# State-space stage: split products, the bias on TensorE, the norm applied after the projection, the series on GpSimd

## What was changed

- The normalised input is stored as a high part (ScalarE copies it to the type float32r) and a low part (VectorE subtracts). The weights of the convolution, of B and C and of z are split likewise, once, on GpSimd. A product is then three float32r products: high·high, high·low, low·high. The step sizes stay one fp32 product of the whole input.
- The bias of the convolution enters as one more product, with three bf16 parts; ScalarE's Silu reads the sum straight from PSUM.
- The gated norm's inverse deviation multiplies the projection's result instead of y: four transposes spread it over the partitions, ScalarE applies the gate, VectorE multiplies and adds.
- Of the softplus, VectorE keeps the absolute value, the maximum, the sum and the reciprocal; the series runs on GpSimd in 20 small instructions.
- Masks and copies of the products of C and B are taken for both sequences at once, and some of VectorE's steps change places.

```diff
+def split_weights(nc, ch, parts, whole):
+
+    high, low = parts
+    ch.link(nc.gpsimd.tensor_copy(high[:], whole))
+    ch.link(nc.gpsimd.tensor_tensor(low[:], whole, high[:].bitcast(F32), ALU.subtract))
...
+                pe.wait_ge(yr_done, i + 1)
+                for t in range(TILES):
+                    last = nc.tensor.transpose(ps_ycol[:, t * P:(t + 1) * P], bc(yr[:, t:t + 1], [P, P]), k.ident[:])
+                last.then_inc(yr_spread, 1)
...
                 if t < 2:
-                    pe.wait_ge(xb_done, 2 * i + t + 1)
+                    pe.wait_ge(xsilu_done, 2 * i + t + 1)
...
+                pe.wait_ge(low_done, n)
 
                 for t in range(TILES):
+                    to = ps_x[t // 2][:, (t % 2) * DIN:(t % 2 + 1) * DIN]
                     for j in range(DCONV):
-                        last = nc.tensor.matmul(ps_x[t // 2][:, (t % 2) * DIN:(t % 2 + 1) * DIN], window(t, j),
-                                                k.wconv[:, j, 0:DIN], start=(j == 0), stop=(j == DCONV - 1))
+                        for a, w in PARTS:
+                            nc.tensor.matmul(to, window(a, t, j), k.wconv[w][:, j, 0:DIN],
+                                             start=(j == 0 and a == 0 and w == 0), stop=False)
+                    last = nc.tensor.matmul(to, k.thirty2[:], k.convb_parts[:], start=False, stop=True)
...
                 for c, ps in enumerate((ps_b, ps_c)):
-                    nc.tensor.matmul(two(ps[:]), k.wxbc[:, DIN + c * P:DIN + (c + 1) * P], hpad[:, :, DCONV - 1:],
-                                     start=True, stop=True).then_inc(bc_ready, 1)
+                    for a, w in PARTS:
+                        last = nc.tensor.matmul(two(ps), k.wbcp[w][:, c * P:(c + 1) * P], inner(a),
+                                                start=(a == 0 and w == 0), stop=(a == 1))
+                    last.then_inc(bc_ready, 1)
...
+                if not first:
+                    pe.wait_ge(gated_done, i)
...
-                    last = nc.tensor.matmul(ps_z[t // 2][:, (t % 2) * DIN:(t % 2 + 1) * DIN], window(t, DCONV - 1),
-                                            k.wz[:], start=True, stop=True)
+                    for a, w in PARTS:
+                        last = nc.tensor.matmul(ps_z[t // 2][:, (t % 2) * DIN:(t % 2 + 1) * DIN],
+                                                window(a, t, DCONV - 1), k.wzp[w][:],
+                                                start=(a == 0 and w == 0), stop=(a == 1))
...
+            def high_part(i):
+                act.wait_ge(hn_ready, i + 1)
+                nc.scalar.copy(inner(0), two(hn[:])).then_inc(high_done, 1)
+
+            def gate(i):
+
+                act.wait_ge(out_ready, i + 1)
+                for b in range(2):
+                    cols = slice(b * T, (b + 1) * T)
+                    last = nc.scalar.activation(gated[:, cols], ps_out[:, cols], ACT.Copy,
+                                                scale=k.mod[:, 1, 2, ds(2 * i + b, 1)])
+                last.then_inc(gated_done, 1)
...
+                if not first:
+                    gate(i - 1)
...
-                    act.wait_ge(xb_done, 2 * i + (b + 1))
-                    v = xs[:, 2 * b:2 * b + 2, :]
-                    last = nc.scalar.activation(v, v, ACT.Silu)
-                last.then_inc(xsilu_done, 1)
+                    act.wait_ge(x_ready, 2 * i + (b + 1))
+                    nc.scalar.activation(xs[:, 2 * b:2 * b + 2, :].rearrange("p t f -> p (t f)"), ps_x[b][:],
+                                         ACT.Silu).then_inc(xsilu_done, 1)
...
+                if more:
+                    high_part(n)
...
+                pool.wait_ge(r_done, n)
+                link(nc.gpsimd.tensor_tensor(ratio[:], ratio[:], expo[:], ALU.mult))
+                link(nc.gpsimd.tensor_tensor(ratio2[:], ratio[:], ratio[:], ALU.mult))
+                link(nc.gpsimd.tensor_tensor(twice[:], ratio[:], ratio[:], ALU.add))
+                link(nc.gpsimd.tensor_tensor(poly[:], ratio2[:], coef(0), ALU.mult))
+                for m in range(1, len(SERIES)):
+                    if m > 1:
+                        link(nc.gpsimd.tensor_tensor(poly[:], poly[:], ratio2[:], ALU.mult))
+                    link(nc.gpsimd.tensor_tensor(poly[:], poly[:], coef(m), ALU.add))
+                link(nc.gpsimd.tensor_tensor(poly[:], poly[:], twice[:], ALU.mult))
+                link(nc.gpsimd.tensor_tensor(dt[:], poly[:], dtx[:], ALU.add))
+                nc.gpsimd.tensor_tensor(adt[:], dt[:], bc(k.negA[:].unsqueeze(1), [P, TILES, H]), ALU.mult
...
+            def low_part(i):
+                dve.wait_ge(high_done, i + 1)
+                nc.vector.tensor_tensor(inner(1), two(hn[:]), inner(0).bitcast(F32), ALU.subtract).then_inc(low_done, 1)
...
+            def from_start_scaled(n):
+                dve.wait_ge(yoff_ready, n)
+                for b in range(2):
+                    last = nc.vector.tensor_tensor(yoff[:, b, :].rearrange("p (h q) -> p h q", q=Q),
+                                                   ps_yoff[:, b * DIN:(b + 1) * DIN].rearrange("p (h q) -> p h q", q=Q),
+                                                   wide(from_start[:, 2 * b + 1, :], Q), ALU.mult)
+                return last
...
-                dve.wait_ge(out_ready, i + 1)
-                gated_add(i, ps_out).then_inc(x_done, 1)
-
-            def normalise_y(i):
+                dve.wait_ge(gated_done, i + 1)
+                dve.wait_ge(yr_spread, i + 1)
+                x = k.xT[:, ds(i * GROUP, GROUP)]
+                link(nc.vector.tensor_tensor(t1[:], gated[:], ps_ycol[:], ALU.mult))
+                nc.vector.tensor_tensor(x, x, t1[:], ALU.add).then_inc(x_done, 1)
+
+            def deviation_y(i):
                 dve.wait_ge(ystd_done, i + 1)
-                link(nc.vector.reciprocal(yr[:], ystd[:]))
-                for t in range(TILES):
-                    last = nc.vector.tensor_scalar(y[:, t, :], y[:, t, :], yr[:, t:t + 1], None, ALU.mult)
-                last.then_inc(yn_done, 1)
+                nc.vector.reciprocal(yr[:], ystd[:]).then_inc(yr_done, 1)
...
-                link(nc.vector.reciprocal(ratio[:], ratio[:]))
-                link(nc.vector.tensor_tensor(ratio[:], ratio[:], expo[:], ALU.mult))
-                link(nc.vector.tensor_tensor(ratio2[:], ratio[:], ratio[:], ALU.mult))
-                link(nc.vector.tensor_scalar(poly[:], ratio2[:], 1.0 / 15, None, ALU.mult))
-                for m in (13, 11, 9, 7, 5, 3):
-                    link(nc.vector.scalar_tensor_tensor(poly[:], poly[:], 1.0 / m, ratio2[:], ALU.add, ALU.mult))
-                link(nc.vector.scalar_tensor_tensor(poly[:], poly[:], 1.0, ratio[:], ALU.add, ALU.mult))
-                link(nc.vector.tensor_scalar(dtx[:], dtx[:], 0.0, None, ALU.max))
-                link(nc.vector.scalar_tensor_tensor(dt[:], poly[:], 2.0, dtx[:], ALU.mult, ALU.add))
-                nc.vector.tensor_tensor(adt[:], dt[:], bc(k.negA[:].unsqueeze(1), [P, TILES, H]), ALU.mult
-                                        ).then_inc(adt_ready, 1)
+                nc.vector.reciprocal(ratio[:], ratio[:]).then_inc(r_done, 1)
                 if more:
                     norm_inverse_dve(nc, dve, ln, n + 1)
-                for b in range(2):
-                    dve.wait_ge(x_ready, 2 * i + (b + 1))
-                    nc.vector.tensor_tensor(xs[:, 2 * b:2 * b + 2, :], ps_x[b][:].rearrange("p (t f) -> p t f", f=DIN),
-                                            bc(k.convb_x[:].unsqueeze(1), [P, 2, DIN]), ALU.add).then_inc(xb_done, 1)
-                    if b == 0:
-                        if more:
-                            norm_divide_dve(nc, dve, ln, n + 1, ps_spread[:])
-                        if not first:
-                            normalise_y(i - 1)
+                    norm_divide_dve(nc, dve, ln, n + 1, ps_spread[:])
+                if not first:
+                    deviation_y(i - 1)
...
+                dve.wait_ge(g_ready, 2 * n)
+                nc.vector.tensor_copy(gcross[:], p23[:, :, P:T]).then_inc(gcross_done, 1)
+                within = p23[:, :, 0:2 * T].rearrange("p b (e l) -> p b e l", e=2)[:, :, :, 0:P]
...
-                                            bc(gdiag[:, t, :].unsqueeze(1), [P, H, P]), ALU.mult).then_inc(mix_done, 1)
-                dve.wait_ge(yoff_ready, n)
-                for b in range(2):
-                    last = nc.vector.tensor_tensor(yoff[:, b, :].rearrange("p (h q) -> p h q", q=Q),
-                                                   ps_yoff[:, b * DIN:(b + 1) * DIN].rearrange("p (h q) -> p h q", q=Q),
-                                                   wide(from_start[:, 2 * b + 1, :], Q), ALU.mult)
-                link(last)
...
+                if more:
+                    low_part(n)
+                    time_step_size(n)
```

(143 more changed lines are left out.)

17 lines of the change are left out of this document (8 added, 9 removed).

## The computation

```python
h = rmsnorm(q, norm_pre_w)
zxbcdt = h @ W_zxbcdt.T
z, xBC = zxbcdt[..., :256], zxbcdt[..., 256:768]
dt = softplus(zxbcdt[..., -4:] + dt_bias)
xp = pad(xBC, 3 rows ahead)
conv_out = conv_b + sum(xp[:, k:k+T, :] * conv_w[:, k] for k in range(4))
x, Bm, Cm = split(silu(conv_out), [256, 384])
y = ssd(x, dt, -exp(A_log), Bm, Cm) + D_param * x   # decayed, causal products of C, B and x
y = rmsnorm(y * silu(z), norm_gated_w)
out = y @ W_out.T + q
```

## Baseline

| what | value |
|---|---|
| time, median of 3 runs | 2469.12 us (2469.06 to 2469.53) |
| profiled execution: its own time, its span | 2470.5 us, 2468.5 us |
| busy over the span | PE 2019.9 us, DVE 1723.3, ACT 1054.0, POOL 366.4 |
| busy in 366 us of the stage (1708 to 2074 us) | PE 332.4 us, DVE 299.6, ACT 206.3, POOL 72.2 |
| granted TensorE clock in that stretch | 1.00 |
| start of one group's masked steps to the next | 33.0 us |

### Its profile

The page is one execution under the profiler, slowest core; times in us unless marked ns, Lnnn a source line. Parts: engine busy times, 40 slices in busy tenths (PEclk is TensorE's granted clock), DMA queues, the critical chain, the costliest instruction groups (busy, mean ns, idle before and its releaser), DMA issues. The chain is left out here.

```text
span 2468.5 us, 42305 instructions
## 1 busy us (share of the span) xinstructions
PE 2019.9 (82%) x13635; PEld 1302.3 (53%) x13635; DVE 1723.3 (70%) x3642; ACT 1054.0 (43%) x2055; POOL 366.4 (15%) x385
## 2 busy tenths in 40 slices
PE   4766788887886899999999999889989988476665
PEld 2433555555554465665566565566666666244333
DVE  5654666666664676677667666587888887488987
ACT  2433444444443333433443332365555555244442
POOL 0320000000006400000000000122122112144443
PEclk9997999999997999999999999899999999678887
DMA  6662222222210000000000000000000000011110
GB/s 203 177 182 78 65 63 60 60 60 64 63 44 1 0 1 1 0 0 0 0 0 0 0 0 0 1 0 0 0 0 0 0 0 1 25 39 42 38 38 21
DMA packets 113072, 81.97 MB, mean 33 GB/s; under 512 B 14248, under 2 KB 105632, under 8 KB 112384
## 3 DMA queue, kind: packets, MB, share of 16 engines
q1 hardware_dynamic: 109144, 75.09, 10.3%
q10 hardware_dynamic: 3880, 6.28, 0.7%
HBM read 49.83 MB, written 27.30 MB: 31 GB/s over the span
## 5 line engine op out<-in xcount | busy, mean ns | idle before, releaser
L1141 ACT ACTIVATE b_act_g<-b_g 128x512 f32<-128x512 f32 x272 | 162.4, 597 | 445.5 <-PE b_c L1072 408.8
L1216 DVE TENSOR_TENSOR b_gu<-b_act_g,b_u 128x512 f32<-128x512 f32 x256 | 176.0, 688 | 220.8 <-ACT b_act_g L1141 209.3
L901 DVE TENSOR_REDUCE a_negmax<-a_s 128x4 f32<-128x1024 f32 (+1 forms) x192 | 234.6, 1222 | 92.6 <-PE a_s L719 92.6
L863 ACT ACTIVATE a_prob<-a_t 128x512 f32<-128x512 f32 x384 | 208.4, 595 | 194.0 <-PE a_t L745 194.0
L1079 PE MATMUL b_out<-b_hid,wd 128*128 128x512 f32 x544 | 279.1, 594 | 8.9 <-DVE xT L1228 8.9
L1564 POOL TENSOR_TENSOR c_adtu<-upto,c_adt 128x512 f32<-128x512 f32 x64 | 64.7, 1041 | 971.5 <-DVE c_adt L1643 971.5
L1068 PE MATMUL b_g<-b_hlow,b_wghigh 128*128 128x512 f32 x272 | 184.0, 676 | 10.8 <-POOL b_wulow L1108 9.9
L1222 DVE TENSOR_TENSOR b_hid<-b_gu,b_c 128x512 f32<-128x512 f32 x256 | 175.8, 687 | 10.9
L739 PE MATMUL a_t<-a_mT,selm 64*128 64x256 bf16 (+1 forms) x1024 | 100.5, 246 | 44.5 <-ACT a_prob L863 44.5
L1399 PE MATMUL c_p<-wconv,c_hpad 128*128 128x256 f32 x512 | 122.2, 388 | 0.0
L1079 PEld LDWEIGHTS b_out<-b_hid,wd 128*128 128x128 f32 x544 | 105.5, 196 | 21.4 <-DVE b_hid L1222 11.1
(11 more groups left out here) (331 smaller groups left out, 4488.9 us busy)
## 6 DMA issues: line engine op xcount, KB each, us to landing
parts_q<-a_partq SPq DMA_DIRECT2D x128, 128.0 KB, 2.3
a_qst<-parts_q SPq DMA_DIRECT2D x128, 128.0 KB
a_kst<-parts_k SPq DMA_DIRECT2D x256, 48.0 KB
parts_k<-a_partk SPq DMA_DIRECT2D x48, 128.0 KB, 2.3
a_kst<-parts_k SPq DMA_DIRECT2D x128, 32.0 KB
d_xg<-xT SPq DMA_DIRECT2D x16, 256.0 KB, 2.3
d_mod<-modrows SPq DMA_DIRECT2D x16, 256.0 KB, 3.2
out<-xT SPq DMA_DIRECT2D x16, 256.0 KB, 2.0
```

Source lines behind the costliest of these rows:

```text
L863: nc.scalar.activation(out, src, ACT.Exp, scale=float(HD) ** -0.5).then_inc(exp_done, 1)
L901: nc.vector.tensor_reduce(out, src, X, ALU.max, negate=True).then_inc(max_done, 1)
L1141: nc.scalar.activation(act_g[:, (p + s) % 2, :], ps_g[(p + s) % 2][:], ACT.Silu).then_inc(silu_done, 1)
L1216: link(nc.vector.tensor_tensor(gu[:, (p + s) % 2, :], act_g[:, (p + s) % 2, :], ps_u[(p + s) % 2][:], ALU.mult))
```

## Timing with the edit

The edit cost 4.6% of the run time.

The changed kernel takes 2585.85 us (median of 4 runs, 2573.93 to 2589.33) against 2469.09 us before: a ratio of 1.0464 (95% interval 1.0430 to 1.0498), 117 us slower. The profiled execution has a span of 2584.5 us.

A forecast was written before the change was run, and what follows sets the result against it. The prediction took TensorE to bound the state-space stage: savings of 2.0 us a group against new waits summed to +1.7 us, times 16 about +28 us, giving 2497 us, range 2466 to 2522.

The forecast's parts named there:

- The direction: Whole kernel: slower, with chance 0.71, against faster 0.20 and within 0.2% 0.09.
- a new 2.7 us here: State-space stage: the two masked-step products wait for ScalarE's Silu, about +2.7 us a group.
- 1.2 us there: Third mask: VectorE first waits for and scales the cross-chunk product, so TensorE loses about +1.2 us a group.
- their sum, +28 us: State-space stage: -2.0 + 2.7 - 0.45 + 0.25 + 1.2 = +1.7 us a group, times 16.
- TensorE sets the pace: State-space stage: TensorE busy 30.15 of 33.0 us, VectorE 27.1; VectorE's lost work pays only where TensorE waits for it.
- the two old waits for y and C that go: TensorE, per group: 1.03 us for the scaled y before its transposes, and 0.45 us for C, are saved.
- the decay's extra delay: State-space stage: the gate projection behind the masked steps delays the decays by some 0.25 us more a group.
- a one-pass product of 256 columns: Convolution on TensorE: 52 of these at an estimated 0.13 us each, 6.7 us a group.
- the old convolution's pass: Convolution before the change: two-pass products at 0.236 us each, 32 of them, 7.5 us a group.
- 0.8 us saved by the sum: Convolution on TensorE: 6.7 us a group instead of 7.5 with one-pass products.
- The forecast's way to a gain: State-space stage: products every 0.107 us and an earlier Silu give about -0.6 us a group, 2459 us; faster had 0.20.

## Looking back

### Why the prediction was wrong

The prediction was 2497 us, in a range of 2466 to 2522 us; the kernel took 2585.9 us. The direction was right and the size was about a quarter of the truth.

**The main cause of the measured outcome** is that two new waits of TensorE let its clock fall to half rate for a third of each group of 512 tokens. The changed order makes TensorE wait 2.58 us for ScalarE's Silu of x ahead of the masked steps, and 1.57 us for VectorE's third mask, because VectorE now first scales the cross-chunk product (what the first tile of a sequence passes to the second). With only these two waits filled by spare products, the changed kernel took 2499.1 us instead of 2585.9, and the granted clock of the stage was 1.00 instead of 0.83. With two such waits (3.1 and 1.6 us) put into the old kernel and its fp32 products kept, it took 2587.8 us instead of 2469.6, at a clock of 0.88 instead of 0.99; about half of that is the waits' own length. By the filled kernel, then, the clock is 87 of the 117 us that the change cost, and 30 us are the waits' own length less the savings.

**The step that failed** is the one that priced each wait by its own length: a new 2.7 us here, 1.2 us there, and every product at full clock. The other terms held roughly: their sum, +28 us, answers to the 30 us that remain when the clock is held up. The other 87 us were no term in it at all. In the trace after, decayed products of the same shape take 1.89 us for 16 at full clock and 3.68 us at half clock, and the clock stays low for some 10 us after the second wait, while TensorE has no gap. A wait therefore costs again on work that lies behind it.

**The sign was in the trace before.** The group whose rows the forecast used had a mean clock of 0.95, while the groups around it had 1.00. In it the centring of the next input took 2.05 us, against 1.10 us in the group before it, and the eight instructions of the convolution behind them 2.52 against 1.89 us. Windows of that group in the kernel before; behind each stand its length, the busy time (and instructions) of PE, PEld, DVE, ACT and POOL, then the granted clock, the DMA share and GB/s:

```profile
1840.00:1873.00 33.00, 30.15 (x147) 21.94 (x145) 27.08 (x62) 18.12 (x39) 6.39 (x5) 0.95 0.00 0
...
1867.00:1868.00 1.00, 1.00 (x11) 1.00 (x9) 0.97 (x3) 0.00 (x0) 0.00 (x0) 0.89 0.00 0
1868.00:1869.00 1.00, 1.00 (x3) 0.58 (x3) 0.96 (x2) 0.00 (x0) 0.00 (x0) 0.50 0.00 0
...
1871.00:1872.00 1.00, 1.00 (x6) 0.84 (x5) 0.83 (x6) 0.98 (x3) 0.00 (x0) 0.90 0.00 0
```

With waits of 1.03, 0.45 and 1.36 us the clock fell once here, for some 3.4 us; it stayed at 1.00 in the nine other groups between 1741 and 2071 us. TensorE had been busy for 7 us when it fell, and the nine others had the same waits, so the trace does not show why it fell in this group. But the clock did move in this stage, and a change that adds waits had to be asked what it does to the clock. The 0.95 had been read and was passed over.

**The rest, point by point.** Right: that TensorE sets the pace, so VectorE's 72.5 us of lost work bring nothing by themselves. Right: both new waits and their causes, 2.7 us predicted and 2.58 measured, 1.2 predicted and 1.57 measured, and the two old waits for y and C that go; TensorE's waits together grew by 3.0 us a group (59.9 against 36.8 us within 410 us, in groups of 40.9 and 33.2 us), where the terms of the sum give 2.7. Too small: the decay's extra delay, 0.25 us predicted, 0.47 measured (1.83 against 1.36). Slightly too high: a one-pass product of 256 columns, 0.13 us predicted; at full clock twelve of them follow each other every 0.119 us, and at half clock every 0.213 us. Too high as well was the old convolution's pass, 0.236 us: that divides a row whose length includes the end of its last product, and 16 of them in the group before (1806.01 to 1809.55 us) take 0.221 us each. The two misses cancel, by luck: 0.8 us saved by the sum, 0.9 us by these paces. The forecast's way to a gain, products every 0.107 us and ScalarE at the Silu a microsecond earlier, did not come: 0.119 us, and a wait of 2.58 us.

The Trainium skill, in its page "TensorE: Matmul & The Clock Gate", section "Loop structure matters more than you think", says that products which follow each other back to back stay at the full clock, and that with a long wait for a DMA between them they run at the lower one. The trace agrees in kind, with waits for ScalarE and VectorE in the place of a DMA: a clock of 1.00 with the waits filled, 0.83 with them open.

**What stays open.** With VectorE adding the bias again, the cross-chunk product scaled behind the four masks again and the rest of the change kept, the kernel took 2488.2 us, still 0.7% over the old one. Its trace shows a longer wait for C (1.9 us against 0.45) and a clock of 0.94. With the scaling alone put back it took 2518.8 us at 0.93, with the bias alone 2535.1 us at 0.85. Whether that kernel would win at a full clock was not measured. Nor do the runs give a rule for how much waiting the clock bears: the 1.84 and 0.17 us a group that the kernel with the filled waits still waits went with a clock of 1.00, the 1.9, 1.4 and 0.7 us of the kernel with both steps put back with 0.94.

### What to carry to other kernels

When a stage is bound by TensorE, price a new wait twice: by its length, and by the work behind it at half clock. Look at the granted clock of single groups before trusting a sum; a group at 0.95 among groups at 1.00 says that the clock moves in this stage, and that a new wait may be expensive. Work that is taken off another engine can be worth nothing if the new order makes TensorE wait for that engine, and filling a gap with spare products, as a test, tells in one run how much of a slowdown is the clock.

### What the runs showed of the hardware

The kernel became faster by 87 us when TensorE was given 17 more products a group, 2499.1 against 2585.9 us.

VectorE's product of x and the step size (128x1024, two operands in SBUF) took 2.78 us before the change and 1.19 us after it. Rows of VectorE and GpSimd before, then after:

```profile
1856.64 2.78 DVE L1675 TENSOR_TENSOR c_xdt<-c_xs,c_dt 128x1024 f32<-128x1024 f32 x1
1860.77 0.76 DVE L1686 TENSOR_TENSOR c_xend<-c_xdt,c_to_end 128x256 f32<-128x256 f32 x2
1855.98 2.36 POOL L1567 TENSOR_TENSOR c_skip<-c_xs,dwide 128x1024 f32<-128x1024 f32 x1 [11.10 <-ACT c_xs L1527]
```

```profile
1878.93 1.19 DVE L1772 TENSOR_TENSOR c_xdt<-c_xs,c_dt 128x1024 f32<-128x1024 f32 x1
1885.09 1.92 DVE L1781 TENSOR_TENSOR c_xend<-c_xdt,c_to_end 128x256 f32<-128x256 f32 x2 [0.59 <-ACT c_to_end L1614]
1884.05 2.34 POOL L1662 TENSOR_TENSOR c_skip<-c_xs,dwide 128x1024 f32<-128x1024 f32 x1 [14.15 <-DVE c_gcross L1774]
```

Before, GpSimd's skip product (x times D_param, 2.36 us) had started at 1855.98 us when VectorE's began at 1856.64; after, the skip product waits for a later copy of VectorE's and starts five microseconds later than VectorE's (1884.05 against 1878.93). It now meets the two scalings of x to the chunk's end, which take 1.92 us instead of 0.76. VectorE was slower where the two overlapped, and GpSimd was not seen to be: its product took 2.34 to 2.36 us in all sixteen groups of both kernels, though part of each product shown ran beside VectorE. VectorE's product before ended 1.08 us after GpSimd's, nearly its whole 1.19 us, as if it had waited for GpSimd's end. So the later start only moved the cost: 1.6 us won, 1.2 us lost. The Trainium skill, in its page "GPSIMD Engine Reference", section "Specifications", says that GpSimd shares its SBUF interfaces with VectorE and contends with VectorE instructions that have two SBUF inputs. The trace agrees with it, by the 2.78 and 1.19 us.
